# Queries and keys turned and split where they are made, and loaded as attention's operands

## The chip, the cores and the metric

The kernel runs on 1 core of one Trainium2 chip. The metric is the device time of one execution in microseconds; of several runs the median stands. Engines are called by their names: TensorE (PE, weight loads PEld), VectorE (DVE), ScalarE (ACT), GpSimd (POOL), SyncE (SP, which here only issues transfers).

## The reference

Two layers work on an activation of 4 x 1024 rows of 256 numbers. The first is a gated cross attention to 64 context rows and a feed-forward layer with quantised weights. The second is a cross attention with a feed-forward layer, and then a block of its own: RMS norm, causal self attention with 16 heads of 16 numbers, and a mixture of four experts. The change touches the self attention of that last block:

```python
h = x * rsqrt(mean(x*x, -1) + eps) * n1_w
q, k, v = h @ wq.T, h @ wk.T, h @ wv.T           # 16 heads of 16
q, k = rms(q, qn_w), rms(k, kn_w)                # per head
w = softmax(causal(q @ k.T / 4))                 # 1024 x 1024 per head and batch
attended = w @ v
```

The queries and keys are needed in full fp32 precision. The kernel gets it from the faster fp32r matmuls by splitting each number into a high part (what fp32r keeps) and a low part (the rest), and by adding high x high, high x low and low x high.

## The kernel before, in words

The program is a row of stages, with a barrier after each. Two of them matter here.

`qkv_stage` works on 32 tiles of 128 rows. In slot s of its loop TensorE makes the product of tile s (`product`, lines 110 to 114 through `mm3`: queries and keys of 512 columns, values of 256, in three split parts each) and turns the rows of tile s + 2 (`turn`, L1791). ScalarE normalises rows (L1819), makes the high part of the turned rows (L1827), copies values out (L1839), squares queries and keys (L1833) and takes a root for every second tile (L1844). VectorE makes the low part (`low`, L1914), sums the squares by head (L1922), inverts the root for every second tile (L1928) and scales (`scale`, L1935). GpSimd improves the inverse root in four small steps for every second tile (L1887 to L1893) and multiplies by the norm's weights (`weigh`, L1876). SyncE stores a tile: for each group of four heads (a quad) queries, keys and values side by side, rows on partitions.

`attention_stage` has 16 items, a batch and a quad each. For an item it needs a stack of 64 rows per head, on partitions: for keys high, low, high and a row of ones, for queries high, high, low and a row that holds the negated largest score of the query. A matmul over these 64 partitions gives the score, and with the fourth part the score less its maximum. Before the change the stack is built with rows of the sequence on partitions and then turned:

- GpSimd builds the stacks of item t + 2 from the loaded tile in seven instructions (`stack`, L2110 to L2126), behind the fourth of its eight `clear_future` (L2135), which zero the weights above the diagonal.
- TensorE turns stacks of item t + 1 with identity matmuls, keys and queries of two head pairs: four units of eight transposes of 128 x 128 (`turn`, L2174). VectorE copies each unit from PSUM into `kT` or `qT` (`copy_turned`, L2281).
- Scores a (`score_a`, L2190, on the diagonal with the mask, L2196) are for the maxima: 24 units an item into a ring of two banks, each read by one reduction of VectorE (`largest`, L2290). The last one is followed by L2294, which writes the negated maxima into the fourth part of the query stack.
- As the fourth part is new now, the query stack is turned once more: four units of four transposes (`turn_q`, L2211), copied by ScalarE (`copy_q`, L2316).
- Scores b (`score_b`, L2222) are keys by queries: 48 units an item through a ring of three banks, each read by an exponential on ScalarE (L2326) into a ring of four weights. `weigh` (L2236) multiplies 12 cells of weights with values; ScalarE copies the sums out (L2331), SyncE stores them with eight small transfers (L2063, L2065).

All engines follow one list, the string `WINDOW`: in window t, F steps are scores a (and `turn`) of items t and t + 1, S steps scores b (and `turn_q`) of item t - 1, W steps the weighted sums of item t - 1, the last two cells of an item one window later. Window 0 has only F steps, the last windows only S and W. SyncE loads queries and keys two items ahead (L2051) and values one ahead (L2056).

## Time and profile before

| | us |
|---|---|
| median of 3 runs | 2520.23 |
| range of the runs | 2519.47 to 2526.38 |
| the profiled execution, its own time | 2528.39 |
| its span, first to last instruction | 2526.7 |
| TensorE busy | 2086.1 (83%) |
| VectorE busy | 1779.2 (70%) |
| ScalarE busy | 1167.7 (46%) |
| GpSimd busy | 616.7 (24%) |
| mean granted clock of TensorE | 0.911 |

Shares over the whole span mix stages with different limits, so each stage is read by itself. The stage that makes queries, keys and values runs from 1123.8 to 1229.0 us, attention from there to about 1817. A matmul's duration in the trace includes its passage through the array; where several follow each other, the step from start to start is what they cost. The clock is a share of 2.4 GHz: 1.00, or 0.50 for 1.2 GHz, with values between where a stretch holds both.

### The profile page before, as it was taken

To read this page: it belongs to the slowest core of one execution; us is meant where nothing else is said; L and a number is where in the kernel's file an instruction comes from. 1 tells how busy PE (TensorE), PEld (TensorE's weight loads), DVE (VectorE), ACT (ScalarE), POOL (GpSimd) and SP (SyncE) were. 2 spreads that over 40 slices of the span, in tenths; PEclk is the share of its full clock that TensorE was granted. 3 is DMA by queue.
4 is the path that set the end of the run, shared out by engine and by line. 5 is a ranking of instruction groups with operands and counts; after the bars stand their busy time and mean duration, and the time that the engine had idled before them with its cause. 6 is when DMAs were issued, how large, how long until landed. Compare 5 with 4: busy or idle time off the path is not lost. (4 is left out here: it accounts for less than half of the span.)

```text
span 2526.7 us, 36078 instructions
## 1 busy us (share of the span) xinstructions
PE 2086.1 (83%) x13162; PEld 1562.4 (62%) x13162; DVE 1779.2 (70%) x2950; ACT 1167.7 (46%) x2308; POOL 616.7 (24%) x758
## 2 busy tenths in 40 slices
PE   4799935453789769959599999999782999999997
PEld 2599924342555459958355555555361888888886
DVE  5577769888577777767678888887174666666664
ACT  2465516442555245427146777777583222222221
POOL 3555500000444124436613333331110000000000
PEclk9899967776899979979789999999795999999998
DMA  3000010000000020004501111110144000000002
GB/s 131 9 1 1 1 52 0 1 1 0 26 11 22 26 79 24 3 17 167 160 12 43 43 44 43 43 36 18 48 142 146 18 17 18 17 18 17 18 1 67
DMA packets 105007, 97.47 MB, mean 39 GB/s; under 512 B 7936, under 2 KB 91648, under 8 KB 104320
## 3 DMA queue, kind: packets, MB, share of 16 engines
q1 hardware_dynamic: 102976, 91.42, 11.6%
q10 hardware_dynamic: 1856, 3.74, 0.4%
q8 instruction: 106, 1.74, 0.3%
q14 instruction: 69, 0.57, 0.1%
HBM read 57.00 MB, written 38.01 MB: 38 GB/s over the span
## 5 line engine op out<-in xcount | busy, mean ns | idle before, releaser
L2290 DVE TENSOR_REDUCE attention_negmax<-attention_psum_a 128x2 f32<-128x1024 f32 (+3 forms) x384 | 354.8, 953 | 74.7 <-PE attention_psum_a L2196 43.8
L2326 ACT ACTIVATE attention_weights<-attention_psum_b 128x512 f32<-128x512 f32 (+3 forms) x768 | 323.1, 498 | 130.9 <-PE attention_psum_b L2222 127.7
L2807 ACT ACTIVATE moe_hf<-moe_psum_hidden 128x512 f32<-128x512 f32 x176 | 105.3, 598 | 331.2 <-PE moe_psum_hidden L114 331.2
L2222 PE MATMUL attention_psum_b<-attention_qT,attention_kT 64*128 64x512 f32 (+3 forms) x768 | 212.5, 419 | 5.4 <-ACT attention_weights L2326 2.5
L2190 PE MATMUL attention_psum_a<-attention_kT,attention_qT 64*128 64x512 f32 (+3 forms) x768 | 177.0, 404 | 12.0 <-DVE attention_negmax L2290 7.9
L2222 PEld LDWEIGHTS attention_psum_b<-attention_qT,attention_kT 64*128 64x128 f32 x768 | 105.1, 189 | 120.0 <-ACT attention_weights L2326 89.4
L2135 POOL TENSOR_SCALAR_AFFINE_SELECT attention_weights<-attention_weights 128x512 f32<-128x512 f32 x128 | 81.5, 637 | 387.1 <-ACT attention_weights L2326 387.1
L2236 PE MATMUL attention_psum_pv<-attention_weights,attention_v_in 128*32 128x512 f32 (+3 forms) x1536 | 165.8, 512 | 0.9 <-POOL attention_weights L2135 0.9
L2190 PEld LDWEIGHTS attention_psum_a<-attention_kT,attention_qT 64*128 64x128 f32 x768 | 91.0, 190 | 58.2 <-DVE attention_negmax L2290 18.2
L1096 PE MATMUL bitnet_psum_bank<-bitnet_xh,W1Q 128*128 128x512 f32 x128 | 54.7, 516 | 42.8 <-DVE bitnet_cv L1260 41.9
L861 POOL TENSOR_TENSOR cross_l_probs<-cross_l_probs,cross_l_mx 128x1024 f32<-128x1024 f32 x32 | 61.0, 1905 | 108.5 <-DVE cross_l_mx L901 108.5
L2196 PE MATMUL attention_psum_a<-attention_mask_halves,attention_eye_halves 64*128 64x128 bf16 x1024 | 87.1, 227 | 0.0
L508 POOL TENSOR_TENSOR cross_l_probs<-cross_l_probs,cross_l_ri 128x1024 f32<-128x1024 f32 x32 | 61.0, 1907 | 96.2 <-DVE cross_l_ri L540 96.2
L1121 PE MATMUL bitnet_psum_bank<-W2Q,bitnet_q 128*128 128x256 bf16 x256 | 36.7, 318 | 53.6 <-DVE bitnet_q L1294 53.6
L844 POOL MEMSET cross_l_vp<- 128x1024 f32 x1 | 1.0, 952 | 327.2 <-POOLq L85 327.2
L2316 ACT CAST attention_qT<-attention_psum_b 128x512 fp32r<-128x512 f32 x64 | 35.9, 589 | 90.5 <-PE attention_psum_b L2211 90.5
L112 PE MATMUL mlp_psum_out<-mlp_W2h,mlp_hh 128*128 128x256 f32 x256 | 74.4, 291 | 0.5 <-DVE mlp_ff L1637 0.5
L112 PE MATMUL cross_l_psum_out<-l_Bh,cross_l_ph 128*128 128x256 f32 x256 | 72.3, 282 | 2.4 <-DVE cross_l_pl L529 2.4
L2768 PE MATMUL moe_psum_out<-e_down_parts,moe_A_high 128*128 128x384 f32 x256 | 73.2, 353 | 0.0
L114 PE MATMUL cross_l_psum_out<-l_Bh,cross_l_pl 128*128 128x256 f32 x256 | 73.0, 285 | 0.0
L113 PE MATMUL cross_l_psum_out<-l_Bl,cross_l_ph 128*128 128x256 f32 x256 | 72.7, 284 | 0.0
L901 DVE TENSOR_REDUCE cross_l_mx<-cross_l_probs 128x16 f32<-128x1024 f32 x32 | 38.9, 1215 | 47.7 <-ACT cross_l_probs L794 47.7
(450 smaller groups left out, 6449.3 us busy)
## 6 DMA issues: line engine op xcount, KB each, us to landing
qkv<-qkv_out SPq DMA_DIRECT2D x32, 512.0 KB, 2.9
attention_qk_in<-qkv SPq DMA_DIRECT2D x16, 512.0 KB, 4.1
attention_v_in<-qkv SPq DMA_DIRECT2D x16, 512.0 KB, 4.0
xf_turned<-after_xs SPq DMA_DIRECT2D x32, 256.0 KB, 2.0
moe_xs<-xf_turned SPq DMA_DIRECT2D x8, 1024.0 KB, 6.4
X<-in_x SPq DMA_DIRECT2D x4, 1024.0 KB, 13.3
residual<-cross_l_out SPq DMA_DIRECT2D x32, 128.0 KB, 1.7
mlp_r<-residual SPq DMA_DIRECT2D x32, 128.0 KB, 2.1
```

Of the source, the lines that this page charges most:

```text
L112: pe.matmul(out, hi, mhi, start=start, stop=False)
L113: pe.matmul(out, hi, mlo, start=False, stop=False)
L114: return pe.matmul(out, lo, mhi, start=False, stop=stop)
L2135: pool.affine_select(out=square, in_=square, compare_op=ALU.is_ge, fill=0.0, base=0, pattern=[[0, 4], [1, P]], channel_multiplier=-1).then ...
L2190: m = pe.matmul(bank[:, e, 0:n_cols], qT[q, k, p, i * P:(i + 1) * P], kT[q, k, p, cols], start=True, stop=not diag)
L2196: m = pe.matmul(bank[:, e, n_cols - P:n_cols], eye2[q, s, :], mask2[q, s, :], start=False, stop=s == 1)
L2222: pe.matmul(bank[:, 0:cols.stop - cols.start], kT[q, k, h // 2, j * P:(j + 1) * P], qT[q, k, h // 2, cols], start=True, stop=True).then_in ...
L2236: m = pe.matmul(pv[32 * h:32 * h + 32, lo:HALF], v_in[:, k, j, 32 * h:32 * h + 32], pt[:, x % PT, h, lo:HALF], start=j == 0, stop=j == 4 * ...
L2290: v.tensor_reduce(nm[:, f, i, 2 * p:2 * p + 2], ring_a[x % 2][:, :, 0:n_cols], AX.X, ALU.max, negate=True)\
L2326: act.activation(pt[:, x % PT, h, lo:HALF], ring_b[(k + y) % 3][:, 0:HALF - lo], ACT.Exp).then_inc(b_read.sem, 1)
L2768: m = pe.matmul(po[o % 4][:], h[:, t], wide[:, c].rearrange("p s n -> p (s n)"), start=c == 0, stop=last)
L2807: act.activation(hf[:, j % 2], hid[u % RING][:], ACT.Gelu).then_inc(act_read.sem, 1)
```

## The change

`qkv_stage` now turns queries and keys itself. After scaling, TensorE turns the 512 columns of tile s - 3 with four transposes into one bank `tq` (`turn_heads`). ScalarE writes the high part times the norm's weight, which is now a number per partition (`high_heads`); VectorE writes the low part (`low_heads`). The next tile's `turn_heads` waits for both. Two tiles at a time are stored turned, the high and the low part apart (`store_parts`, 512 KB each), and the values of each tile by themselves (`store_values`, 256 KB, in runs of 512 bytes). The normalising of rows goes from ScalarE to GpSimd, `weigh` goes away, and mean square, root, inverse and root steps come for each tile instead of every other. The fill of the output buffers shrinks from 8192 to 2048 columns.

`attention_stage` loads the parts straight into `kT` and `qT`: for each of six places in the stack and each of two heads of a pair one transfer of 16 partitions, 12 an item (`load_qk`). Ones stand in `kT` from the start. `stack`, `turn`, `copy_turned` of stacks, `turn_q` and `copy_q` go. The maxima get eight rows of their own in the stack, one for each tile of 128 queries, of which each is zero outside its tile: VectorE writes them into `spread`, TensorE turns that with two transposes (`turn_largest`), VectorE copies (`copy_turned`), and GpSimd expands it with four selects over 8 partitions (`expand`); it also zeroes these rows ahead of an item (`clear_rows`, two fills). The list has 85 steps instead of 92: 25 F, 48 S, 12 W. Window t now begins with the last 21 scores b and the last 8 weighted sums of item t - 2, and then takes the first 27 scores and 4 sums of item t - 1.

```diff
 def qkv_stage(nc, G, D, Q):
-    TWO, QK, HN, OUT = 2, 5, 4, 8
-    LAST = TILES + 6
+    QK, HN, OUT, TWO, HL = 4, 4, 4, 2, 4
+    LAST = TILES + 5
...
+                def turn_heads(n):
+                    pe.wait_ge(qn_ready, n + 1)
+                    if n:
+                        pe.wait_ge(high_ready, n)
+                        pe.wait_ge(low_ready, n)
+                    for q in range(QUADS):
+                        m = pe.transpose(tq[:, q * P:(q + 1) * P], qn[:, n % 2, q * P:(q + 1) * P], G["EYE"][:])
+                    m.then_inc(heads_turned, 1)
...
-                for s in range(TILES):
-                    product(s)
+                for s in range(LAST):
+                    if s < TILES:
+                        product(s)
                     if s + 2 < TILES:
                         turn(s + 2)
+                    if 0 <= s - 3 < TILES:
+                        turn_heads(s - 3)
...
+                def high_heads(n):
+                    act.wait_ge(heads_turned, n + 1)
...
+                    act.activation(part_of(n, 0), by_quad(tq[:]), ACT.Identity, scale=qkw[:, 0:1]).then_inc(high_ready, 1)
...
+                def low_heads(n):
+                    v.wait_ge(high_ready, n + 1)
...
+                    v.scalar_tensor_tensor(part_of(n, 1), by_quad(tq[:]), qkw[:, 0:1], part_of(n, 0).bitcast(F32), ALU.mult, ALU.subtract)\
+                     .then_inc(low_ready, 1)
...
                 for s in range(LAST):
                     if s + 1 < TILES:
                         low(s + 1)
-                    if s % 2 == 1 and 0 <= s - 3 < TILES:
-                        guess((s - 3) // 2)
-                    if 0 <= s - 4 < TILES:
-                        scale(s - 4)
+                    if 0 <= s - 3 < TILES:
+                        scale(s - 3)
+                    if 0 <= s - 2 < TILES:
+                        guess(s - 2)
                     if 0 <= s - 1 < TILES:
                         sums(s - 1)
+                    if 0 <= s - 4 < TILES:
+                        low_heads(s - 4)
 def attention_stage(nc, G, D):
+    WINDOW = "FWSSFFSSFFSSWFSSSFWFSSFSSWSFSFSSWSSFSSSFSSFSWSFFSSWWFSSFSSFSSWSSFSFSSSWFSSFSWSSFWSFSS"
+    LATE_S, LATE_W = 21, 8
...
-                def load_qk(n, k):
-                    done(stacked, sp, n - BUFS + 1)
-                    sp.dma_start(qk_in[:, k], src[bass.ds(n, 1)].rearrange("o t p e -> p (o t) e")[:, :, 0:P])\
-                      .then_inc(qk_loaded[k], 16)
+                def load_qk(n):
+                    k = n % BUFS
+                    done(b_made, sp, NB * (n - BUFS + 1))
+                    for to, parts, w in ((kT, K_PARTS, 1), (qT, Q_PARTS, 0)):
+                        for part, at in zip(parts, SLOTS):
+                            rows = D["QT"][part, n % BATCH, n // BATCH, w * 4 * HD:(w + 1) * 4 * HD].rearrange("(p e d) s -> e d p s", p=2, e=2)
+                            for e in range(2):
+                                sp.dma_start(to[KEYS * e + at:KEYS * e + at + HD, k].bitcast(F32), rows[e]).then_inc(qk_loaded[k], 16)
...
+                def turn_largest(n):
+                    g = f_at["m", n, None]
+                    negmax_ready.done(pe, n + 1)
+                    a_read.done(pe, g - 1)
+                    for p in range(2):
+                        m = pe.transpose(ring_a[g % 2][:, 0, p * P:(p + 1) * P], spread[:, p].rearrange("q e r -> q (e r)"), G["EYE"][:])
+                    m.then_inc(a_made.sem, 1)
...
+                            pool.affine_select(out=qT[rows, n % BUFS, p].rearrange("q (i t) -> q i t", t=P), in_=bc(own, [BT, BT, P]),
+                                               compare_op=ALU.is_equal, fill=0.0, base=0, pattern=[[1, BT], [0, P]], channel_multiplier=-1)\
+                                .then_inc(expanded.sem, 1)
...
+                        pool.memset(qT[rows, n % BUFS].bitcast(F32), 0.0).then_inc(rows_cleared.sem, 1)
```

How the list moves the work shows on TensorE where an item's maxima have just been closed. Before, in a window's first quarter (`attention_psum_a` are the banks of scores a, `attention_psum_b` of scores b, `attention_psum_pv` the weighted sums):

```order
L2190 MATMUL attention_psum_a<-attention_kT,attention_qT 128x128 x2
L2196 MATMUL attention_psum_a<-attention_mask_halves,attention_eye_halves 128x128 x4
L2190 MATMUL attention_psum_a<-attention_kT,attention_qT 128x128 x2
L2196 MATMUL attention_psum_a<-attention_mask_halves,attention_eye_halves 128x128 x4
L2211 MATMUL attention_psum_b<-EYE,attention_q_stack 128x128 x4
L2190 MATMUL attention_psum_a<-attention_kT,attention_qT 128x256 x2
L2196 MATMUL attention_psum_a<-attention_mask_halves,attention_eye_halves 128x128 x4
L2190 MATMUL attention_psum_a<-attention_kT,attention_qT 128x256 x2
L2196 MATMUL attention_psum_a<-attention_mask_halves,attention_eye_halves 128x128 x4
L2211 MATMUL attention_psum_b<-EYE,attention_q_stack 128x128 x8
L2190 MATMUL attention_psum_a<-attention_kT,attention_qT 128x384 x2
L2196 MATMUL attention_psum_a<-attention_mask_halves,attention_eye_halves 128x128 x4
```

Now, at the same point of a window:

```order
L2199 MATMUL attention_psum_a<-attention_kT,attention_qT 128x128 x2
L2205 MATMUL attention_psum_a<-attention_mask_halves,attention_eye_halves 128x128 x4
L2240 MATMUL attention_psum_pv<-attention_weights,attention_v_in 32x512 x4
L2225 MATMUL attention_psum_b<-attention_qT,attention_kT 128x512 x2
L2214 MATMUL attention_psum_a<-EYE,attention_negmax_spread 128x128 x2
L2199 MATMUL attention_psum_a<-attention_kT,attention_qT 128x128 x2
L2205 MATMUL attention_psum_a<-attention_mask_halves,attention_eye_halves 128x128 x4
L2225 MATMUL attention_psum_b<-attention_qT,attention_kT 128x512 x2
L2199 MATMUL attention_psum_a<-attention_kT,attention_qT 128x256 x2
L2205 MATMUL attention_psum_a<-attention_mask_halves,attention_eye_halves 128x128 x4
L2199 MATMUL attention_psum_a<-attention_kT,attention_qT 128x256 x2
L2205 MATMUL attention_psum_a<-attention_mask_halves,attention_eye_halves 128x128 x4
```

The sixteen transposes of the query stack stood between scores a, and scores b began after them; now scores b of the item before stand there, and two transposes of the maxima.

VectorE in the stage that makes queries and keys, two tiles before:

```order
L1914 SCALAR_TENSOR_TENSOR qkv_xl<-qkv_psum_turned,qkv_n,qkv_xh 128x128 x2
L1928 RECIPROCAL qkv_rr<-qkv_root 128x64
L1935 TENSOR_TENSOR qkv_qn<-qkv_psum_qk,qkv_rr 128x512
L1922 TENSOR_REDUCE qkv_total<-qkv_sq 128x32
L1914 SCALAR_TENSOR_TENSOR qkv_xl<-qkv_psum_turned,qkv_n,qkv_xh 128x128 x2
L1935 TENSOR_TENSOR qkv_qn<-qkv_psum_qk,qkv_rr 128x512
L1922 TENSOR_REDUCE qkv_total<-qkv_sq 128x32
```

And now:

```order
L1945 SCALAR_TENSOR_TENSOR qkv_xl<-qkv_psum_turned,qkv_n,qkv_xh 128x128 x2
L1964 TENSOR_TENSOR qkv_qn<-qkv_psum_qk,qkv_rr 128x512
L1958 RECIPROCAL qkv_rr<-qkv_root 128x32
L1952 TENSOR_REDUCE qkv_total<-qkv_sq 128x32
L1971 SCALAR_TENSOR_TENSOR qkv_parts<-qkv_psum_heads_turned,qkv_qkw,qkv_parts 128x4x128
```

The reciprocal comes for each tile, and a tile ends with the low part of the turned heads, for which the next four transposes wait.

## Rows read from the trace of the kernel before

**Rows 1.** Timeline of VectorE, the line that closes an item's maxima; start and length in us.

```profile
1279.19 0.21 DVE L2294 TENSOR_TENSOR attention_q_stack<-attention_negmax 128x32 f32<-128x32 f32 x1
...
1317.11 0.22 DVE L2294 TENSOR_TENSOR attention_q_stack<-attention_negmax 128x32 f32<-128x32 f32 x1
...
1774.70 0.21 DVE L2294 TENSOR_TENSOR attention_q_stack<-attention_negmax 128x32 f32<-128x32 f32 x1
```

**Rows 2.** Windows: length, busy us of PE, PEld, DVE, ACT, POOL, clock, DMA share, GB/s.

```profile
720.00:760.00 40.00, 35.07 (x200) 22.46 (x201) 30.51 (x43) 21.35 (x39) 15.58 (x12) 1.00 0.05 17
...
1160.00:1180.00 20.00, 19.37 (x112) 16.39 (x110) 15.61 (x37) 15.19 (x44) 15.63 (x28) 1.00 0.59 206
...
1266.00:1280.00 14.00, 9.22 (x61) 5.55 (x60) 12.31 (x14) 0.00 (x0) 0.00 (x0) 0.74 0.01 1
...
1346.00:1379.00 33.00, 32.70 (x308) 18.05 (x306) 27.20 (x30) 23.38 (x56) 11.81 (x15) 1.00 0.15 42
...
1775.00:1782.00 7.00, 5.29 (x37) 3.11 (x38) 0.00 (x0) 5.77 (x15) 1.27 (x2) 1.00 0.00 0
...
1788.00:1800.00 12.00, 11.48 (x42) 4.17 (x42) 0.00 (x0) 8.73 (x17) 0.64 (x1) 0.50 0.06 13
...
1793.00:1796.00 3.00, 2.74 (x13) 0.77 (x10) 0.00 (x0) 2.56 (x5) 0.00 (x0) 0.50 0.22 46
```

**Rows 3.** Timeline of TensorE, stage that makes queries, keys and values, first and last product.

```profile
1133.25 0.77 PE L112 MATMUL qkv_psum_qk<-qkv_wh,qkv_xh 128*128 128x512 f32 x1 [7.30 <-DVE qkv_xl L1914]
...
1214.87 0.28 PE L114 MATMUL qkv_psum_v<-qkv_wh,qkv_xl 128*128 128x256 f32 x1
```

**Rows 4.** Timeline of TensorE in a steady window of attention.

```profile
1371.17 1.09 PE L2174 MATMUL attention_psum_a<-EYE,attention_k_stack 128*128 128x128 f32 x8
...
1372.19 0.50 PE L2222 MATMUL attention_psum_b<-attention_qT,attention_kT 64*128 64x512 f32 x2
```

**Rows 5.** Waits from 1313 to 1709 us: total, times, longest.

```profile
PEld attention_psum_b L2222 <- ACT attention_weights L2326: 61.7, 132, 0.8
```

**Rows 6.** Single lines of attention: duration ns min/median/max, first and last start us.

```profile
L2316 ACT CAST attention_qT<-attention_psum_b x64: 586/587/616, 1281.0 to 1777.3; 128x512 fp32r<-128x512 f32 x64
...
L2281 DVE CAST attention_qT<-attention_psum_a x32: 1212/1225/1226, 1242.5 to 1736.7; 128x1024 fp32r<-128x1024 f32 x32
...
L2135 POOL TENSOR_SCALAR_AFFINE_SELECT attention_weights<-attention_weights x128: 637/637/639, 1289.4 to 1810.6; 128x512 f32<-128x512 f32 x128
```

**Rows 7.** Timeline of GpSimd and VectorE at the start of the same stage.

```profile
1123.84 6.93 POOL L1895 MEMSET qkv_out<- 128x8192 f32 x1 [13.75 <-POOLq L85]
...
1123.99 6.93 DVE L1941 TENSOR_SCALAR qkv_qkw<-qkv_qkw 128x256 f32<-128x256 f32 x1
```

**Rows 8.** DMA issues: count, KB each, us to landing; and durations of the stores' issues.

```profile
qkv<-qkv_out SPq DMA_DIRECT2D x32, 512.0 KB, 2.9
...
attention_qk_in<-qkv SPq DMA_DIRECT2D x16, 512.0 KB, 4.1
...
L2063 SPq DMA_DIRECT2D attended<-attention_attended x128: 302/312/1352, 1301.9 to 1814.5; - x128
```

**Rows 9.** Timeline of TensorE at the start of attention; in brackets the idle time before.

```profile
1238.80 1.97 PE L2174 MATMUL attention_psum_a<-EYE,attention_k_stack 128*128 128x128 f32 x8 [23.66 <-DMA attention_mask_halves<-attention_mask_a]
...
1246.20 0.33 PE L2190 MATMUL attention_psum_a<-attention_kT,attention_qT 64*128 64x128 f32 x2 [1.32 <-DVE attention_qT L2281]
```

**Rows 10.** Costliest groups of the page: busy us, mean ns of one, idle before.

```profile
L2290 DVE TENSOR_REDUCE attention_negmax<-attention_psum_a 128x2 f32<-128x1024 f32 (+3 forms) x384 | 354.8, 953 | 74.7 <-PE attention_psum_a L2196 43.8
```

**Rows 11.** Timeline of TensorE and ScalarE in the last stretch of attention.

```profile
1794.94 1.94 PE L2236 MATMUL attention_psum_pv<-attention_weights,attention_v_in 128*32 128x512 f32 x8
...
1811.83 0.59 ACT L2331 COPY attention_attended<-attention_psum_pv 128x512 f32<-128x512 f32 x1 [1.43 <-PE attention_psum_pv L2236]
```

**Rows 12.** Groups by line from 1140 to 1230 us: busy us, mean ns of one, idle.

```profile
L1876 POOL TENSOR_TENSOR qkv_out<-qkv_qn,qkv_qkw 128x512 f32<-128x512 f32 x32 | 41.3, 1293 | 1.2
...
L1935 DVE TENSOR_TENSOR qkv_qn<-qkv_psum_qk,qkv_rr 128x512 f32<-128x512 f32 x32 | 21.0, 655 | 2.7 <-POOL qkv_rr L1893 2.1 <-POOL qkv_out L1876 0.6
```

More of the change, by code:

```diff
@@ L1852, in _ @@
                 high(0)
-                for n in range(2, 4):
-                    normalise(n)
                 for s in range(LAST):
@@ L1990, in attention_stage, with window @@
-    late = [("v", NV - 2), ("v", NV - 1), ("c", 1)]
-    def a_base(t):
-        return NA * t + len(TURNS)
-    def place(t, entry):
-        if isinstance(t, int) and t == ITEMS - 1:
-            return a_units.index(entry[1])
-        return first.index(entry)
-    def b_base(n):
-        return NB * n
+    NB, NV = len(b_units), len(cells)
+    WINDOW = "FWSSFFSSFFSSWFSSSFWFSSFSSWSFSFSSWSSFSSSFSSFSWSFFSSWWFSSFSSFSSWSSFSFSSSWFSSFSWSSFWSFSS"
+    LATE_S, LATE_W = 21, 8
+    def window(t):
+        count = {"F": 0, "S": -LATE_S, "W": -LATE_W}
+        for step in WINDOW:
+            x = count[step]
+            count[step] += 1
+            if step == "F":
+                n = t - 1 if x == 1 else t
+                entry = ("m", n, None) if x == 1 else ("a", n, a_units[max(x - 1, 0)])
+            elif step == "S":
+                n = t - 1 + x // NB
+                entry = ("b", n, b_units[x % NB])
+            else:
+                n = t - 1 + x // NV
+                entry = ("v", n, cells[x % NV])
+            if 0 <= n < ITEMS:
+                yield entry
@@ L2004, in done, with b_at @@
+    f_at = {}
+    for t in range(ITEMS + 2):
+        for kind, n, unit in window(t):
+            if kind in "am":
+                f_at[kind, n, unit] = len(f_at)
+    def b_at(n, unit):
+        return NB * n + b_units.index(unit)
     def done(sig, eng, count):
-        if not isinstance(count, int) or count > 0:
+        if count > 0:
             sig.done(eng, count)
-    def schedule(eng, body):
-        for t in range(ITEMS + 2):
-            body(t, t % BUFS, t // BUFS, 0 < t <= ITEMS, t > 1)
```

497 lines of the change are left out of this document (214 added, 283 removed).

## The prediction

> **What bounds the kernel now.** I read the page first, then the windows by stage, the timeline of one steady window, and what the engines wait for. About 0.3% of this kernel's time (7.6 us) is what a measurement can tell from no change.
>
> The change touches two stages. Attention lasts from 1229.0 to about 1817 us. Its pace is the pace of one item: the line that closes an item's maxima runs at 1279.19, 1317.11 and lastly 1774.70 us [rows 1], so the 14 windows from item 2 to item 15 took 457.6 us, 32.7 each. In such a window TensorE is busy 32.7 of 33 us, VectorE 27.2, ScalarE 23.4 and GpSimd 11.8, at a granted clock of 1.00 [rows 2]. TensorE bounds it. 48 transposes in a window are pure layout work: four units of eight in `turn` (L2174) and four units of four in `turn_q` (L2211).
>
> The stage that makes queries, keys and values is bound by TensorE too: 19.4 of 20 us busy, VectorE 15.6, ScalarE 15.2, DMA 0.59 [rows 2]. Its first product starts at 1133.25 us and the last ends at 1214.87 + 0.28 = 1215.15 [rows 3]: 81.9 us for 32 tiles, 2.56 each.
>
> **Attention, a steady window.** Removed on TensorE: a unit of eight transposes starts at 1371.17 and the next score at 1372.19 [rows 4]: 1.02 us, 0.13 a transpose, 4.1 for all 32 of them in `turn`, and half as much, 2.1, for the 16 in `turn_q`. The duration of a single one, which a list of groups would show, is latency and would overstate this twofold; what counts is the step from start to start. Added: one unit of two transposes, `turn_largest`, 0.13 each and 0.1 around it, 0.3 us. So 32.7 - 6.2 + 0.3 = 26.8 us if TensorE stays without gaps.
>
> It will not quite. From 1313 to 1709, twelve windows, its weight loads waited 61.7 us for ScalarE to free a bank [rows 5], 5.1 a window. Most of that hides behind the matmul before it, and the window's row shows only 0.3 us idle, but the transposes were work to do in such moments. Bounds: 0 and half of the 5.1, 2.6 us. I take 0.8, near the lower end since the array's idle row is near zero: **27.6 us a window**, range 26.8 to 29.4.
>
> No other engine is above that. VectorE loses four casts of 1.22 us [rows 6] and gains a copy of 256 columns (a quarter of that cast, with its start about 0.4): 27.2 - 4.9 + 0.4 = 22.7. ScalarE loses four casts of 0.59 [rows 6]: 21.0. GpSimd loses its whole splitting, seven instructions, and gains four selects over 1024 columns and two fills of 2048. The select over 512 took 0.64 us and a fill of 8192 took 6.93 [rows 6, 7], so about 5.1 for the new selects and 3.5 for the fills; with the eight old selects, 5.1, together 13.7 us. These sit ahead of `clear_future` on its queue, and the weighted sums wait for that. By the list of the window the fills start after the last score of an item, about 13 us in, and delay the next square to about 17.6. Its product stands at place 61 of 85, near 19.8. The margin is 2 us, and the selects have more. I cost it at nothing; if GpSimd is slower by more than those 2 us the excess comes once a window.
>
> SyncE: an item's queries and keys are now 12 transfers of 128 KB, 1.57 MB, instead of one of 512 KB. They are issued when the item before last has been scored, about 12 us into the window. Small transfers out of 16 partitions ran at 46 GB/s with a DMA share of 0.22 [rows 2], which is 209 GB/s with the engines full: 7.5 us. With 12 issues of 0.31 and a landing time of 4.1 us [rows 8] they land at about 20 to 24, before the 27.6 at which item t+1 starts. Cost 0. The eight stores behind them on the queue have half a window in hand.
>
> The Trainium skill (SBUF — State Buffer, Door 1: The DMA port swizzle) says that bandwidth follows the ports that a transfer's partitions reach, four of sixteen for sixteen partitions, 27.2 GB/s each; by that page 1.57 MB one after another would take an estimated 14.4 us, and the sum would carry about 18 us more. The row just cited gives nearly twice that rate, for stores; the loads are not shown here.
>
> 14 windows: 457.6 - 14 x 27.6 = **-71.2 us** (-82.4 to -46).
>
> **Attention, filling.** Window 0 lasts from the first score at 1246.20 [rows 9] to 1279.19, window 1 to 1317.11 [rows 1], 70.9 us. In window 0 only maxima are made. It loses the four casts, 4.9 us, and the waits for their transposes; what is left is 24 reductions at a mean of 0.953 [rows 10], 22.9 us, and little gaps: 24. Window 1 now holds 27 of 48 scores and 4 of 12 weighted sums. VectorE needs about 22 for it; TensorE about 18 at full clock and twice that at the half clock that part of window 0 had (0.74 granted from 1266 to 1280) [rows 2]. I take 29, between 22 and 36. Filling: 53, **-17.9** (-25 to -11).
>
> **Attention, start.** TensorE waits 23.66 us for the mask halves, until 1238.80, and first scores at 1246.20 after 32 transposes and four casts [rows 9]. Now the halves stand behind 12 loads instead of 3 (nine more at 0.31 and 1.57 MB ahead of them, 3 to 7 us later), but no transposes follow. That gives 1242 to 1246; I take 1243.5, **-2.7** (-6 to +4).
>
> **Attention, draining.** After the last maxima at 1774.70 come 48 scores, 16 transposes and 14 weighted sums, until the copy at 1811.83 [rows 1, 11]. Now it is 69 scores and 20 sums. Added: five sums over 512 columns at 1.0 (1.94 at half clock [rows 11]) and one of 0.8, and 21 scores at 0.17 (a pair lasts 0.50 with its latency [rows 4]), 9.3 us; removed the 16 transposes, 2.1. That is 7.2 at full clock. From 1788 to 1800 the clock read 0.50 [rows 2], so I add a third: **+9.4** (+5 to +16).
>
> **The stage before, per tile.** TensorE: of 2.56 us two transposes are 0.26 and about 0.1 is idle (19.4 of 20 busy), so a product takes 2.2; four more transposes of 0.13 come, 2.97. VectorE: 15.6 of 20 us are 2.0 a tile; the reciprocal comes each tile instead of every other, +0.15, and the new low half is a pass over 512 PSUM columns like the scale's 0.66 [rows 12]; 2.8. ScalarE loses the normalising and gains the high half, a pass twice as wide: 15.2 of 20 us are 1.95 a tile now, and it stays below 2.4. GpSimd drops `weigh` (1.29) [rows 12] for the normalising and runs the four root steps each tile, 0.3 each. But the heads' transposes share one bank `tq`. Followed from the end of product s-1: ScalarE does values, high, root and square by 1.7 us and the high heads by 2.35; VectorE, which does lows, scale, reciprocal and sums first, ends the low heads at 3.5. Only then may the next four transposes go, 0.55, and a product, 2.2. That is 6.3 us for two tiles, 3.15 each. Bounds 2.97 and 3.8 (nothing of the chain overlapped with the product). Sum 32 x (3.15 - 2.56) = **+18.9** (+13 to +40). The DMAs carry 25.2 MB instead of 16.8 and half of the added packets are short; at 0.59 share now that is about 0.75 of the longer stage.
>
> Start: GpSimd's fill of 8192 columns took 6.93 us and VectorE's small product over `qkw` (L1941) as long beside it, to 1130.9 [rows 7]; only then could the weights be split and the first product start at 1133.25. The fill is now 2048 columns, 1.8, behind three normalisings. First product at 1129.4: **-3.9**. End: from 1215.15 to 1228.99, 13.8 us; now four more rounds of transposes, high and low halves at 2.1 each, then stores and a landing of 2.9 [rows 8]: 14.0, **+0.2**.
>
> **Sum**: -71.2 - 17.9 - 2.7 + 9.4 + 18.9 - 3.9 + 0.2 = -67. Against the profiled execution, 2528.4 us with a span of 2526.7, that gives 2461. The median shown is 8.2 us lower, so **2453 us**.
>
> **Rivals.**
> 1. *TensorE keeps waiting for banks.* The 5.1 us a window of [rows 5] stand open: with the last bound, and ScalarE's 21 us crowded into 27, a window is 30 us. 2453 + 14 x 2.4 = 2487. For: VectorE and ScalarE rise to 80% of a window. Against: ScalarE is busy 23.4 of 33 us today and has room. Chance 0.10.
> 2. *Loads land late.* From 15.6 us on (27.6 - 12.0) every microsecond costs 14. Did the loads run at half the rate of the stores cited above, 15 us for 1.57 MB, and land 1.5 later, they would be 0.9 late, 13 in all, and 7 more at the start: 2473. The stores speak against it. Chance 0.07. It is what the port rule of the Trainium skill (SBUF — State Buffer) amounts to here.
> 3. *The bank `tq` serialises the earlier stage* at 3.8 us a tile: +21, 2474. Chance 0.07.
> 4. *The clock falls* (the slower end). Place: steady windows of attention. TensorE would leave gaps it does not leave now; after 76% busy (1775 to 1782) it read 0.50 from 1788 on, while at 88% (720 to 760) it kept 1.00 [rows 2]. If a share x of the 27 us runs at half clock a window lasts 27.6 + 27x; from x = 0.18 the gain of 67 us is gone. At one half: 41 us, 14 x 13.5 = +189, 2642. Against: 27 of 27.6 us is 97% busy. Chance 0.04.
> 5. *The earlier stage drops to half clock*: product 4.3 us for part of it, +40, 2493. Busy there falls to about 94%, and 0.78 of the 2.97 us are transposes. In a steady window of attention, where 6.2 of 32.7 us are transposes, the clock read 1.00 [rows 2], so chance 0.02. The Trainium skill (TensorE: Matmul & The Clock Gate, Part 4: PE-mode transpose) says transposes do not count as busy in the same way, which would speak for this rival; the window just cited does not show it.
> 6. *The windows close up to 26.2* because TensorE's hidden waits go with the transposes: 2433. Chance 0.04.
> 7. *Nothing is freed*, another handshake sets about 32 us: no change. The pairing of [rows 4] speaks against it. 0.02.
>
> **Numbers.** The forecast with its bounds has the remaining 0.64. Its terms rarely all go one way: about 2436 to 2478. The range 2430 to 2487 adds rivals 2, 3, 6 and the lower part of 1, and leaves out about 0.2. Faster 0.94, same 0.02, slower 0.04.
>
> **What would show it.** Steps between the lines that close the maxima near 27.6 with TensorE above 95% busy and clock 1.00; scoring starting near 3 us before where it did in its stage; loads landed before an item's first score; the earlier stage at 3.15 a tile with TensorE waiting for the low heads; a drain some 9 us longer. A step above 30 us, a granted clock below 1.00 in steady windows, or more than 3.5 us a tile would prove the forecast wrong.

## The result, and the profile after

The changed kernel takes 2457.72 us, median of 4 runs (2451.11 to 2460.51). The kernel before takes 2520.32. The ratio is 0.974, 95% interval 0.972 to 0.977: faster by 2.6%. The profiled execution took 2455.71 us with a span of 2453.9, 72.8 less than the span before. The medians are 62.6 apart, since the profiled execution of before was 8.1 us above its median and this one 2.0 below.

Timeline of VectorE, the line that closes an item's maxima (start and length in us), to be held against [rows 1]:

```profile
1289.74 0.21 DVE L2281 TENSOR_TENSOR attention_negmax_spread<-attention_negmax 128x32 f32<-128x32 f32 x1
...
1317.30 0.22 DVE L2281 TENSOR_TENSOR attention_negmax_spread<-attention_negmax 128x32 f32<-128x32 f32 x1
...
1702.59 0.22 DVE L2281 TENSOR_TENSOR attention_negmax_spread<-attention_negmax 128x32 f32<-128x32 f32 x1
```

The last two are 14 steps apart: 385.3 us, 27.52 each, where [rows 1] gave 32.7. Windows of the changed kernel (length, busy us of PE, PEld, DVE, ACT, POOL, clock, DMA share, GB/s), against [rows 2]:

```profile
1160.00:1180.00 20.00, 18.04 (x112) 15.10 (x111) 16.10 (x37) 12.93 (x38) 10.67 (x38) 1.00 0.74 237
1248.00:1264.00 16.00, 0.00 (x0) 0.00 (x0) 10.97 (x8) 1.28 (x1) 11.28 (x8) 0.50 1.00 147
1277.00:1290.00 13.00, 9.03 (x46) 4.24 (x46) 12.29 (x14) 0.00 (x0) 0.00 (x0) 0.50 0.67 116
1371.80:1399.20 27.40, 27.23 (x266) 14.08 (x258) 22.49 (x27) 21.27 (x51) 13.02 (x14) 1.00 0.53 89
...
1720.00:1726.00 6.00, 5.74 (x45) 2.39 (x37) 0.00 (x0) 4.77 (x12) 1.21 (x2) 1.00 0.06 14
```

In a steady window TensorE is busy 27.2 of 27.4 us: it is still the bound, with less to do. In the stage before it is busy 90% of the time instead of 97%. At attention's start the DMA engines are full (share 1.00) and move only 147 GB/s. The last line is from the drain: there the clock stayed at 1.00, where [rows 2] had 0.50.

Timeline of TensorE (in brackets the idle time before a row and what ended it): first and last product, the turned heads of two neighbouring tiles between them, and attention's first score.

```profile
1127.69 0.76 PE L112 MATMUL qkv_psum_qk<-qkv_wh,qkv_xh 128*128 128x512 f32 x1 [2.06 <-DVE qkv_xl L1945]
...
1186.35 0.63 PE L1833 MATMUL qkv_psum_heads_turned<-EYE,qkv_qn 128*128 128x128 f32 x4 [0.16 <-DVE qkv_parts L1971]
...
1189.75 0.63 PE L1833 MATMUL qkv_psum_heads_turned<-EYE,qkv_qn 128*128 128x128 f32 x4 [0.44 <-DVE qkv_parts L1971]
...
1231.35 0.28 PE L114 MATMUL qkv_psum_v<-qkv_wh,qkv_xl 128*128 128x256 f32 x1
...
1264.05 0.47 PE L2199 MATMUL attention_psum_a<-attention_kT,attention_qT 64*128 64x128 f32 x2 [22.38 <-DMA attention_mask_halves<-attention_mask_a]
```

From 1127.69 to 1231.63 are 103.9 us for 32 tiles, 3.25 each. The turned heads wait for `low_heads` (L1971), as forecast. Attention's first instruction is at 1248.10.

Waits of the changed kernel over the 14 steady windows (total us, times, longest), against [rows 5]:

```profile
PEld attention_psum_b L2225 <- ACT attention_weights L2310: 75.0, 127, 0.8
...
PEld attention_psum_a L2199 <- DMA attention_qT<-heads_turned: 7.6, 12, 1.1
```

The waits for banks are still there, 5.4 us a window, and still hide behind the matmuls. The second row is new: TensorE waits for an item's loads. One such place, with SyncE's issues of the same item:

```profile
1494.30 2.65 SPq L2081 DMA_DIRECT2D attention_kT<-heads_turned  x6
...
1508.81 0.33 PE L2199 MATMUL attention_psum_a<-attention_kT,attention_qT 64*128 64x128 f32 x2 [0.81 <-DMA attention_qT<-heads_turned]
```

From the first issue to the score that had waited for the landing are 14.5 us. The last copy of attention starts at 1740.39:

```profile
1740.39 0.58 ACT L2315 COPY attention_attended<-attention_psum_pv 128x512 f32<-128x512 f32 x1 [1.49 <-PE attention_psum_pv L2240]
```

The account of the 72.8 us, each term between the same two events in both profiles. The first product is counted from the start of the span: of its 5.6 us, 5.2 lie inside the stage (behind VectorE's product over `qkw`, at 1123.99 and now at 1123.59), and by 0.4 the stages before it, which the change leaves alone, ended sooner.

| term | forecast | measured |
|---|---|---|
| 14 windows, 32.69 to 27.52 | -71.2 | -72.3 |
| filling, 70.9 to 53.3 | -17.9 | -17.7 |
| attention's start, 17.2 to 16.0 | -2.7 | -1.3 |
| drain, 37.1 to 37.8 | +9.4 | +0.7 |
| 32 tiles, 2.56 to 3.25 | +18.9 | +22.0 |
| first product | -3.9 | -5.6 |
| end of that stage, 13.8 to 16.5 | +0.2 | +2.6 |
| all behind the last copy | 0 | -1.4 |
| sum (of the unrounded measured terms) | -67 | -72.8 |

### The profile page after: what moved, and what is told of

It is laid out like the page before. It is cut to its first block and busy times, and to the rows that moved or that the text cites. A ratio compares the mean times of both kernels' runs of the same rounds, so it can differ in the third digit from the quotient of the medians.

```text
span 2453.9 us, 35302 instructions
## 1 busy us (share of the span) xinstructions
PE 2006.6 (82%) x12554; PEld 1505.7 (61%) x12554; DVE 1730.5 (71%) x2953; ACT 1141.7 (47%) x2260; POOL 621.9 (25%) x816
## 5 line engine op out<-in xcount | busy, mean ns | idle before, releaser
L2275 DVE TENSOR_REDUCE attention_negmax<-attention_psum_a 128x2 f32<-128x1024 f32 (+3 forms) x384 | 349.8, 953 | 68.9 <-PE attention_psum_a L2205 37.0
L2225 PE MATMUL attention_psum_b<-attention_qT,attention_kT 64*128 64x512 f32 (+3 forms) x768 | 218.2, 415 | 5.2 <-ACT attention_weights L2310 2.8
L2225 PEld LDWEIGHTS attention_psum_b<-attention_qT,attention_kT 64*128 64x128 f32 x768 | 116.0, 187 | 104.3 <-ACT attention_weights L2310 94.8
L2139 POOL TENSOR_SCALAR_AFFINE_SELECT attention_qT<-attention_negmax_turned 8x1024 fp32r<-8x1024 f32 x64 | 69.5, 1086 | 148.0 <-DVE attention_negmax_turned L2289 144.8
L2205 PE MATMUL attention_psum_a<-attention_mask_halves,attention_eye_halves 64*128 64x128 bf16 x1024 | 93.2, 233 | 0.0
```

Source lines behind the costliest of these rows:

```text
L2205: m = pe.matmul(bank[:, e, n_cols - P:n_cols], eye2[q, s, :], mask2[q, s, :], start=False, stop=s == 1)
L2225: pe.matmul(ring_b[y % 3][:, 0:cols.stop - cols.start], kT[q, k, h // 2, j * P:(j + 1) * P], qT[q, k, h // 2, cols], start=True, stop=True ...
L2275: v.tensor_reduce(nm[:, f, i, 2 * p:2 * p + 2], ring_a[g % 2][:, :, 0:n_cols], AX.X, ALU.max, negate=True)\
```

## The experiments

Each is an edit of the changed kernel. Where the text names a ratio, it is to the kernel before, run on the same chip; the changed kernel's own is 0.974.

**e1, two banks for the turned heads.**

```diff
-        turned = [ps(f"turned{k}", [P, KC * P]) for k in range(2)]
+        turned = ps("turned", [P, KC * P])
-        pv, tq = ps("v", [P, DIM]), ps("heads_turned", [P, 2 * DIM])
+        pv, tq = ps("v", [P, DIM]), [ps(f"heads_turned{k}", [P, 2 * DIM]) for k in range(2)]
...
                 def turn_heads(n):
-                    if n:
-                        pe.wait_ge(high_ready, n)
-                        pe.wait_ge(low_ready, n)
+                    if n >= 2:
+                        pe.wait_ge(high_ready, n - 1)
+                        pe.wait_ge(low_ready, n - 1)
...
```

> The turned heads get two banks in turn (the turned rows share one instead). Theory: in the stage before attention the next four transposes wait for the low heads, and that makes a tile 3.25 us where TensorE's own work is about 3.0. Then a tile falls to 3.0 (2.95 to 3.1), the stage is 7 us shorter (5 to 10) and the kernel near 2450. Rival A: VectorE (16.1 of 20 us) or the DMA (share 0.73) already sets 3.25: no change within 2 us. Rival B: the one bank for turned rows is a new wait of the same size: no change or slower by up to 5 us.

Measured: 2449.62 us, ratio 0.971 (0.969 to 0.973). A tile takes 3.08 us, the products 98.5 us instead of 103.9. Its window, to be held against the first of the changed kernel's windows above:

```profile
1160.00:1180.00 20.00, 19.11 (x118) 15.98 (x117) 16.71 (x39) 14.08 (x38) 11.40 (x40) 1.00 0.79 256
```

TensorE is at 96% again: the one bank cost 0.17 us a tile. VectorE and the DMA, which do more per microsecond here, were not the bound. In the waits from 1140 to 1220 (total us, times, longest) stands what is late next, `scale`, 0.4 us a tile for the weight loads:

```profile
PEld qkv_psum_heads_turned L1833 <- DVE qkv_qn L1964: 9.4, 25, 0.4
```

The medians are 8 us apart, and the intervals of the two ratios overlap. What the profile shows of it are the 5.4 us of the products; the rest is within what executions differ by.

**e2, four buffers of an item's operands.**

```diff
-    BUFS = 3
+    BUFS = 4
```

> Four buffers of an item's operands instead of three, so that its loads are issued a window's first 12 us earlier. Theory A: the loads take 14 to 15 us from the first issue and land just as the next item starts; TensorE's 11 us of waits for attention_qT from 1310 to 1702 are real. Then the step between the lines that close the maxima falls from 27.5 to 26.8 (26.6 to 27.1), 14 times 0.7 = 10 us less, and 4 us of it goes to the two further fills of ones at the start: net -6 (2448 to 2454). Theory B: TensorE's work fills 27.2 to 27.5 us by itself: the step stays 27.5 and the kernel is 0 to 5 us slower.

Measured: 2455.50 us, ratio 0.973 (0.971 to 0.975). The steps are 27.25 to 27.27, without exception, where the changed kernel's are 27.25 to 28.04. The median is 2 us below the changed kernel's, too little to be told apart; the steps show it: the late loads cost 0.26 us a window, 3.6 in all. The floor that TensorE sets is 27.26, above the 26.8 that both theory A and the prediction's lower bound had. TensorE is busy 27.14 of 27.30 us there:

```profile
1371.80:1399.10 27.30, 27.14 (x262) 14.08 (x258) 22.52 (x27) 21.25 (x51) 13.02 (x14) 1.00 0.49 89
```

**e3, sixteen transposes more an item.**

```diff
-                    for p in range(2):
+                    for p in [0, 1] * 9:
                         m = pe.transpose(ring_a[g % 2][:, 0, p * P:(p + 1) * P], spread[:, p].rearrange("q e r -> q (e r)"), G["EYE"][:])
```

> The unit that turns the maxima does its two transposes nine times over, 16 more an item. If TensorE's work bounds a window each costs its start-to-start step of 0.13 us: 2.1 us an item, step 29.6 instead of 27.5, kernel +31 us (26 to 36). If the loads or a handshake set the pace, they are absorbed: step under 28.2, kernel under +12.

Measured: 2486.04 us, ratio 0.985 (0.983 to 0.988), 28 us above the changed kernel. Most steps are 29.0, 1.77 above the floor of e2: 0.11 us a transpose. So such work isn't absorbed by waits, and taking 48 transposes away is what the change lives on.

```profile
1403.50:1432.50 29.00, 28.83 (x277) 15.65 (x274) 22.43 (x27) 21.24 (x51) 13.02 (x14) 1.00 0.47 84
```

**e4, the loads spread over all partitions.**

```diff
-                                sp.dma_start(to[KEYS * e + at:KEYS * e + at + HD, k].bitcast(F32), rows[e]).then_inc(qk_loaded[k], 16)
+                                if n < BUFS:
+                                    sp.dma_start(to[KEYS * e + at:KEYS * e + at + HD, k].bitcast(F32), rows[e]).then_inc(qk_loaded[k], 16)
+                                else:
...
+                                    half = D["QT"][part, n % BATCH, n // BATCH, (2 * w + e) * 32:(2 * w + e + 1) * 32].rearrange("r (a c) -> (r a) c", a=4)
+                                    sp.dma_start(other[:, k, x], half).then_inc(qk_loaded[k], 16)
```

> From the fourth item on the twelve transfers of an item bring as many bytes (128 KB each) to all 128 partitions of a tile that nothing reads, instead of to 16 partitions of the operands; the scores of these items are then made of old keys and queries. Theory: 16 partitions at a time are what makes a load slow (last landing 9 us after its issue); wide, a transfer lands 3 to 4 us after issue, the twelve are bound by their issues (about 5 us), and the step falls to 26.8 as with a fourth buffer (kernel 2446 to 2452). Rival: the rate is that of the packets or of the memory: landing stays at 4.4 to 7.5 us and the step at 27.5.

Measured: 2453.30 us, ratio 0.973 (0.971 to 0.975), step 27.26. Same bytes, same number of transfers, same memory; what the kernel leaves out is to bring the operands of the fourth and all later items to where the scores read them. DMA issues of this kernel from 1405 to 1422, and of the changed one from 1490 to 1509 (KB each, median us from issue to landing):

```profile
attention_wide<-heads_turned SPq DMA_DIRECT2D x12, 128.0 KB, 2.3
```

```profile
attention_kT<-heads_turned SPq DMA_DIRECT2D x6, 128.0 KB, 4.6
attention_qT<-heads_turned SPq DMA_DIRECT2D x6, 128.0 KB, 8.1
```

And the steady windows as a whole, of this kernel and then of the changed one:

```profile
1315.93:1697.61 381.68, 379.25 (x3611) 196.69 (x3606) 314.54 (x365) 297.18 (x701) 178.64 (x194) 1.00 0.28 83
```

```profile
1317.30:1702.59 385.29, 379.34 (x3610) 196.41 (x3606) 314.70 (x365) 297.21 (x701) 178.64 (x194) 1.00 0.50 83
```

Both move 83 GB/s, one with the DMA engines busy for 0.28 of the time and the other for 0.50. So the way in which the loads reach the buffers makes them slow, and not the memory or the number of bytes. The edit changes two things at once, the partitions (128 instead of 16) and the packets (1 KB instead of 4, four times as many). That the longer packets are the slow ones is unlikely but not tested by itself.

**e5, the old order of the window.** The list is that of before without its turning steps, seven F first.

```diff
-    WINDOW = "FWSSFFSSFFSSWFSSSFWFSSFSSWSFSFSSWSSFSSSFSSFSWSFFSSWWFSSFSSFSSWSSFSFSSSWFSSFSWSSFWSFSS"
-    LATE_S, LATE_W = 21, 8
+    WINDOW = "FFFFFFFSSFSSWSFSSSFSWSSSFWSSFSWSSSFFSFSSWSWSSFSSFSWSFSSFSSFSWFSSSFSSWFSSSWSFSSFSWWSSS"
+    LATE_S, LATE_W = 0, 2
```

> The changed kernel with the window's list before, less its turning steps: scores b of an item all in the window behind its maxima (LATE_S 0, LATE_W 2), seven F steps first. Theory: the seven units of scores a at a window's start run at VectorE's 0.95 us each while TensorE has 0.4 us of work in each, so a window gains 3 to 4 us of gaps (step 30.5 to 31.5 instead of 27.5); filling is 5 us longer (48 scores b in window 1 instead of 27), the drain 8 us shorter (48 scores and 14 sums instead of 69 and 20). Kernel 2495 to 2515. Rival: the order only moves waits about, TensorE's work sets the step: step under 28, kernel within 5 us of 2457.

Measured: 2636.96 us, ratio 1.044 (1.042 to 1.046): slower than the kernel before. Against the changed kernel it loses 179 us, where the theory gave 38 to 58. Timeline of TensorE at the start of a window's scores b, and the windows around it:

```profile
1535.60 0.79 PE L2225 MATMUL attention_psum_b<-attention_qT,attention_kT 64*128 64x512 f32 x2 [6.16 <-POOL attention_qT L2139]
```

```profile
1525.60:1528.00 2.40, 2.05 (x29) 1.32 (x27) 1.88 (x5) 0.62 (x3) 1.35 (x2) 1.00 0.49 121
1528.00:1534.00 6.00, 1.22 (x16) 0.60 (x12) 2.63 (x4) 0.00 (x0) 5.75 (x5) 0.67 1.08 146
1534.00:1546.00 12.00, 10.40 (x64) 5.46 (x64) 4.01 (x5) 6.13 (x15) 3.38 (x5) 0.50 0.31 46
1546.00:1566.00 20.00, 19.21 (x161) 8.59 (x160) 14.12 (x14) 14.35 (x32) 2.54 (x4) 0.97 0.11 35
```

Scores b wait 6.2 us for `expand` on GpSimd, not a little at each F step. In that gap the clock falls to 0.50 and stays there for some 12 us of work. The step is 39.4 us on average. TensorE's part in it, over the 14 windows:

```profile
1327.79:1879.84 552.05, 450.81 (x3615) 221.46 (x3613) 317.69 (x364) 294.06 (x700) 178.62 (x194) 0.82 0.34 58
```

It is idle for 7.2 us a window instead of 0.4, and busy for 32.2 instead of 27.1 with nearly the same matmuls, as part of them run at half clock. The slowest of the rivals, a fallen clock in steady windows, thus happens with a list that doesn't cover the expansion.

**e6, 3.6 us more on GpSimd ahead of an item.**

```diff
+                        if n >= BUFS:
+                            pool.memset(idle[rows, n % 2], 0.0)
                         pool.memset(qT[rows, n % BUFS].bitcast(F32), 0.0).then_inc(rows_cleared.sem, 1)
```

> GpSimd fills an unused tile of the same size beside each fill of the maxima's rows, 3.6 us more ahead of an item. The prediction gave its queue a margin of 2 us; in the profile of the changed kernel the first square behind the fills is done 0.7 us before TensorE weighs it. Theory: the excess over that margin comes once a window: 2.9 us, step 30.2 to 30.4, kernel +38 to +44 (near 2498). By the margin of 2 us it would be +1.6 a window, +22. Rival: other slack of TensorE takes it up: step under 28, kernel under +8.

Measured: 2518.45 us, ratio 0.998 (0.997 to 0.999), 61 above the changed kernel: more than all three expectations. TensorE's row shows the wait, and the window behind it the rest:

```profile
1404.32 1.93 PE L2243 MATMUL attention_psum_pv<-attention_weights,attention_v_in 128*32 128x512 f32 x8 [2.81 <-POOL attention_weights L2162]
```

```profile
1404.00:1410.00 6.00, 5.68 (x30) 2.14 (x30) 2.09 (x2) 2.30 (x6) 2.02 (x4) 0.50 0.97 182
```

The fills add 3.6 and the wait is 2.8, so the margin is 0.8 us, as the profile of the changed kernel said (0.7), and not 2. The step grows by 4.2 on average, from 27.5 to 31.7. 2.8 are the wait; the rest is work behind it at half clock. The window shown is one of five whose step is 32.7 to 33.3, with 6 us at 0.50; in eight others it is 31.5 to 31.6 and the mean clock of the window 0.95 instead of 0.90, which makes an estimated 3 us at 0.50. The last step is 27.3.

**e7 and e8, another start; and together with e1 and e2.** The mask halves go through ScalarE's queue, the ones of later items are filled by GpSimd.

```diff
-                for n in range(BUFS):
+                for n in range(1):
                     for e in range(2):
                         v.memset(kT[KEYS * e + ROWS:KEYS * e + ROWS + HD, n].bitcast(F32), 1.0).then_inc(ones_ready, 1)
```

> At attention's start the mask halves go through ScalarE's queue beside the first item's loads, and the ones of items 1 and 2 are filled by GpSimd, so VectorE fills 4 us instead of 13.5. Theory: the first item's twelve loads, 14 to 15 us from first issue to landing, set the start: first score 14.5 us after the stage's start instead of 16.0, -1.5, and nothing else changes (2452 to 2458). Rival: the halves and the fills of VectorE set it: first score 8 to 11 us after the stage's start, -6.

> Two banks for the turned heads, four buffers, and the start of e7 together. Theory: they add: -8 for the banks, -4 for the step of 27.26 instead of 27.5, -1.5 for the start: 2442 to 2446. Rival: the further fills of GpSimd (14 at the start) delay the first maxima's expansion or the loads of item 0 collide with those of items 1 and 2: 2450 or more.

Measured: e7 2456.64 us, ratio 0.972 (0.970 to 0.974). The first score comes 15.7 us after the stage's start, 0.3 sooner than in the changed kernel's profile. In six other profiles with the changed kernel's start (e1, e3, e4, e5, e6, e11) it comes after 16.5 to 18.0 us, so a gain of 0.3 or even 1.5 is within what executions differ by. The rival's 8 to 11 us are refuted: neither the fills nor the halves set the start, and the row now names the first item's loads:

```profile
1261.29 0.47 PE L2196 MATMUL attention_psum_a<-attention_kT,attention_qT 64*128 64x128 f32 x2 [22.13 <-DMA attention_qT<-heads_turned]
```

e8: 2451.85, ratio 0.971 (0.968 to 0.973). Tile 3.10, step 27.26, but the first score 16.8 us after the stage's start: no better than e1 alone.

**e9, e10, e11, small matmuls of the identity to hold the clock**, on the kernel of e1. e9 has the first of the three calls, e10 the first two, e11 only the last.

```diff
+                def keep_warm(bank, times):
+                    for _ in range(times):
+                        pe.matmul(bank, G["EYEB"][:], G["EYEB"][:], start=True, stop=True)
...
+                keep_warm(pv[:, 0:P], 150)
...
+                            if n == 0 and t == 0:
+                                keep_warm(pv[:, 0:P], 6)
...
+                                keep_warm(ring_a[0][:, 0, 0:P], 2)
```

> The kernel of e1 with 150 small matmuls of the identity into an idle bank while TensorE waits for the first loads of attention (some 16 us at half clock, beside the wait). Theory: the clock is at half through the filling because TensorE stood idle for the 17 us before it; kept busy there it starts near full, but window 0 leaves gaps again, so little is kept: granted clock of the first 10 us above 0.7, filling 1 to 3 us shorter than e1's 51.2, kernel 2446 to 2449. Rival: filling is bound by VectorE throughout and the clock is worth nothing: 51 us. Rival on the other side: the small matmuls run past the landing of the loads and delay the first score by 2 to 6 us.

> As e9, and six such matmuls behind each unit of scores a of window 0, where VectorE sets the pace. Theory: TensorE's gaps of window 0 are filled, the clock is full from early in window 0, and window 1, which took 25.5 to 27.6 us at about half clock until its middle, takes 22 to 23: filling 46 to 48 us, kernel near 2445. Rival: the clock stays at half, and a unit of scores a with its six takes longer than VectorE's 0.95 us: filling 55 to 60 us, kernel near 2456.

> The kernel of e1 with two small matmuls ahead of each of the last item's 48 scores b. Theory: the drain took 46.3 us in e1's profile and 37.8 in that of the changed kernel because the clock fell to half in the one and not in the other; with the gaps filled it stays at 1.00 and the drain takes 38 to 42 us, the kernel 2443 to 2449. Rival: the fall doesn't depend on the gaps: the clock falls all the same, and the extra matmuls, about 0.1 us a score, 0.2 at half clock, make the drain 50 to 55 us, the kernel 2453 or more.

Measured: e9 2454.48 us, ratio 0.972 (0.969 to 0.974). The clock read 1.00 from 1250 to 1258 and 0.50 again from 1266 on; the filling took 52.7 us, against 51.2 in e1 and 53.2 in e11, which has the same start and filling as e1: no gain. e10: 2457.28, ratio 0.973 (0.970 to 0.975), filling 61.5 us, with TensorE busy without a gap at half clock from 1266 to 1284:

```profile
1266.00:1275.00 9.00, 9.00 (x63) 5.51 (x63) 5.62 (x7) 0.00 (x0) 0.00 (x0) 0.50 1.05 225
1275.00:1284.00 9.00, 9.00 (x64) 5.74 (x63) 5.65 (x7) 0.00 (x0) 0.00 (x0) 0.50 0.87 155
```

Its rival held: nothing is won there. e11: 2479.27, ratio 0.983 (0.979 to 0.987), runs from 2461 to 2489: slower than the changed kernel, though 1.3 to 2.1% faster than the kernel before. Neither theory held. In its profile the clock does stay at 1.00 through the drain:

```profile
1710.00:1716.00 6.00, 6.00 (x46) 2.65 (x45) 0.00 (x0) 4.28 (x8) 1.27 (x2) 1.00 0.01 3
1716.00:1722.00 6.00, 6.00 (x39) 3.04 (x38) 0.00 (x0) 3.43 (x11) 1.64 (x3) 1.00 0.10 23
```

but the drain takes 50.3 us, 12.5 more than the changed kernel's at the same clock. 48 pairs of small matmuls at 0.22 us each, not the 0.1 of the theory, are 10.6 of it. Why its other runs are up to 29 us longer than the profiled one (2460.55) is open; no profile shows one of them.

**e12, e1 and e2 together.**

> The two banks of e1 and the four buffers of e2, with the start as in the changed kernel. Theory: they are in different stages and add: ratio to the kernel before 0.970 (0.9695 to 0.9715), step 27.26 us, tile 3.08 us, near 2447 where the kernel before takes 2521. Rival: the two further fills of ones and the loads of item 3, which now fall into window 0, take the 3.6 us back: ratio that of e1, 0.9708, or above.

Measured: 2449.85 us, ratio 0.971 (0.969 to 0.974). Tile 3.10, step 27.26: both edits do their part in the profile, and the first score comes 18.4 us after the stage's start where e1 had 17.2. Against e1 it is no gain that can be measured. e1, e8 and e12 cannot be told apart. The ratio of each is 0.003 below that of the changed kernel, and the intervals overlap: that they are better rests on the shorter tiles and steps of their profiles.

## Why the prediction was right, and where it was not

The forecast was 2453 us and the median is 2457.72; the change is -62.6 between the medians and -72.8 between the profiles, against -67. The mechanism was the one described, but that the number is so near is partly luck: in the steady window and in the sum, terms that were mis-sized cancel.

**The steady window** carried it. TensorE was the bound and stayed it (e3: added transposes are not absorbed), and the step is 27.5 against 27.6. Its parts were mis-sized in opposite directions. The 14 windows of the kernel before as a whole, to be held against those of the changed one under e4:

```profile
1317.11:1774.70 457.59, 452.51 (x4227) 249.97 (x4223) 373.16 (x402) 323.67 (x756) 151.97 (x196) 1.00 0.14 38
```

Divided by 14, TensorE's busy time went from 32.3 to 27.1 us: 5.2 less, where the forecast took away 5.9 (6.2 less 0.3). That is 0.11 us for each of the 46 transposes fewer, as in e3, and not the 0.13 read from one unit of eight. The 0.8 of new gaps for banks did not come: TensorE was idle for 0.4 us a window before and is so now, with the waits for the loads among it; in e2 it is 0.2. And the loads, costed at nothing, cost 0.26.

**The loads** are the step whose reason failed: "they land at about 20 to 24, before the 27.6". Issued 12.6 us after the maxima were closed, they took 14.5 us, not 8 to 12, and landed at 27. The stores' row gave 209 GB/s with the engines full, and it was taken over to loads that put 128 KB on 16 partitions; those get 147 with share 1.00 at attention's start. A share of busy engines says nothing of the rate at which they move (e4: 83 GB/s at 0.28 and at 0.50). Rival 2 named this case; its price of 13 us was too high because it took 15 us and 1.5 for the landing, and the loads landed 14.5 us after the first issue. The Trainium skill (SBUF — State Buffer, Door 1: The DMA port swizzle), by which four of sixteen ports are reached and an estimated 14.4 us result, agrees in size with the 14.5 measured, and with e4. The near equality may be partly chance: the 14.5 include issue and landing, and the 147 GB/s measured at attention's start are more than the 109 that four ports give by that page's figure.

**GpSimd**: the cost of nothing held, the margin did not: 0.8 us (e6) instead of 2. The selects and fills themselves took 4.54 and 3.65 us for an item, against 5.1 and 3.5.

**Filling**: 53.3 against 53, as 25.7 and 27.6 us for windows 0 and 1, against 24 and 29: again two small errors that cancel.

**Attention's start**: -1.3 measured, -2.7 forecast. With 16.5 to 18.0 us in six other profiles with this start, against the 17.2 of the one profile of before, no gain is shown here.

**Drain**: the term of +9.4 measured +0.7. A third was added for a half clock that this execution did not have, while the 37.1 of before contained one, and for 19 us, not only for the 12 of [rows 2]. The row of before, and one of e7, whose drain has the same length of half clock:

```profile
1783.00:1802.00 19.00, 18.48 (x72) 5.94 (x71) 0.00 (x0) 11.35 (x26) 1.45 (x3) 0.50 0.07 16
```

```profile
1712.00:1731.00 19.00, 18.48 (x90) 6.82 (x91) 0.00 (x0) 11.84 (x28) 2.54 (x4) 0.50 0.06 14
```

e7's drain takes 44.0 us, so against the 37.1 of before the added work costs 6.8, near the 7.2 that the forecast had at full clock. Over the profiles of this study with the same scores and sums, the drain takes 37.8 us where the clock stays at 1.00 (the changed kernel, e12), and 40.7 to 46.3 where it falls for a while (e1 to e4, e6 to e10). What decides between the two in one execution is open; e11 shows that filled gaps go with a full clock, in one profile. The sum, -67 for -72.8, missed by 5.8 us and this term alone by 8.7, because the stage before and its end cost 5.5 us more than forecast.

**The stage before**: `tq` serialises, and by as much as was said: 0.17 us (e1) against 3.15 - 2.97 = 0.18. What was too small is TensorE's pace without it, 3.08 and not 2.97. The work was sized rightly, 96% of 3.08 is 2.94 us, but the 2.97 had no idle time in it, and 0.14 a tile is left. The wait for `scale` is the likely cause; no run removes it. Its end was 2.6 us longer instead of 0.2: the last rounds of turned heads follow each other in 2.7 us and not 2.1, at half clock. The first product came 1.7 us earlier than said. Rival 5 did not happen: the clock read 1.00 with TensorE at 90%. So the rule on transposes that spoke for it, of the Trainium skill (TensorE: Matmul & The Clock Gate, Part 4: PE-mode transpose), does not show here; nor does it in e3, where 18 transposes of each item follow one another and the window reads 1.00, though other matmuls fill most of that window.

**The clock** (rival 4) did not fall in steady windows, for the reason given, but the chance of 0.04 leaned on the new list. With the list of before (e5) the same kernel takes 2637 us, close to the rival's 2642, though by another split: of the 12.2 us above the floor of e2, 7 are idle time, for which the forecast had no term, and 5 are work at half clock.

**The other rivals.** 1 did not come: the waits for banks are 5.4 us a window as before and stay hidden. 6 did not either: with the loads out of the way a window is 27.26 us, not 26.2.

## What to carry to other kernels

Where TensorE is full, count the steps from start to start of what goes away, and take the sum, from more than one place: here one unit gave 0.13 us a transpose and the whole of 14 windows 0.11. The weight of the argument is in showing that nothing else is near. Then look at what was costed at nothing, as its margin is the number to check: here two margins (loads 0, GpSimd 0.8 us) were all but used up, and behind the second lies a clock that turned a gap of 2.8 us into a loss of more than 4 (e6). A rate for transfers is to be taken from transfers that reach as many partitions, not from the share of busy engines. And a stage whose clock falls in some executions only, like the drain, is no place to read a gain of a few us from a single profile.

## What the runs showed of the hardware

- Twelve transfers of 128 KB to 16 partitions each took 14.5 us from first issue to landing; one to 128 partitions, in packets of 1 KB instead of 4, landed 2.3 us after its issue (e4). At the same 83 GB/s the DMA engines were busy for 0.50 and for 0.28 of the time.
- Waits of TensorE of 6.2 us (e5) and 2.8 us (e6) in otherwise full windows were followed by a granted clock of 0.50, for about 12 us and for 3 to 6 us.
- In e10 TensorE was busy all of the time from 1266 to 1284, after gaps, and the clock read 0.50 throughout.
- A drain with the same scores and sums ran at 1.00 throughout in two profiles (37.8 us) and at 0.50 for part of it in nine (40.7 to 46.3).
- A pair of 128x128 bf16 matmuls took 0.22 us of TensorE between two scores (e11).
